# A sigmoid stage on two engines or on three: GpSimd takes the rounding and every third product

**Profiler page.** How to read it: one execution, slowest core, us unless ns; L and a number is a source line. 1 busy time by engine, 2 the same in 40 slices (tenths; PEclk the granted TensorE clock), 3 DMA queues, 4 the chain that set the end, 5 groups by cost and what they waited for, 6 DMA issues and landing times.

```text
span 930.9 us, 28085 instructions
## 1 busy us (share of the span) xinstructions
PE 836.9 (90%) x10526; PEld 638.9 (69%) x10527; DVE 624.3 (67%) x1389; ACT 498.1 (54%) x985; POOL 214.9 (23%) x179
## 2 busy tenths in 40 slices
PE   6999999995999988599689998999898999999993
PEld 5888888884444433244378886776566888888883
DVE  5677777787645999799866646566834656656562
ACT  4566666655444999588655536566532233233330
POOL 1000000000000000000000002755571456866665
PEclk9999999998999999799799999999999999999998
DMA  7416101020000000000024446346327857877773
GB/s 179 101 24 135 44 19 23 19 42 13 1 0 1 1 0 0 0 1 0 1 48 124 113 128 175 108 117 198 115 81 173 107 83 107 121 103 103 98 98 46
DMA packets 122065, 66.32 MB, mean 71 GB/s; under 512 B 90866, under 2 KB 115845, under 8 KB 121991
## 3 DMA queue, kind: packets, MB, share of 16 engines
q1 hardware_dynamic: 106094, 42.01, 22.1%
q0 software_dynamic: 15856, 23.27, 13.2%
q10 hardware_dynamic: 40, 0.01, 0.0%
HBM read 19.20 MB, written 28.27 MB: 51 GB/s over the span
## 4 chain that ended last, share of the span: by engine, by line
PE 54%; DVE 24%; issue 7%; ACT 7%; DMA 3%; POOL 2%; POOLq 1%; SPq 1%; ACTq 0%; DVEq 0%
PE ps L679 12%; PE ps L908 7%; PE ps L925 7%; PE ps L602 7%; DVE maxes L1434 6%; PE ps L705 5%; PE ps L799 4%; PE ps L785 3%; DVE big L1454 3%; PE ps L721 3%; PE ps L741 2%; POOL out L549 2%; ACT big L981 2%; DVE big L1311 2%; DVE cstate L1308 2%
## 5 line engine op out<-in xcount | busy, mean ns | idle before, releaser
L549 POOL DMA_INDIRECT out<-tmp,wt_l x78 | 125.1, 1604 | 96.3 <-issue 65.0
L1207 ACT ACTIVATE tmp<-ps,b_t 128x256 f32<-128x256 f32 x156 | 65.4, 470 | 145.3 <-PE ps L908 145.3
L503 POOL MEMSET wt_l<- 128x532 f16 x1 | 0.5, 541 | 554.1 <-PE ps L705 554.1
L679 PE MATMUL ps<-xh,wt_h 128*128 (+1 forms) x288 | 111.9, 388 | 16.5 <-DVE maxes L1434 9.5
L602 PE MATMUL ps<-big 128*128 128x64 f16 x3072 | 102.1, 194 | 16.1 <-DVE big L1316 15.1
L602 PEld LDWEIGHTS ps<-big 128*128 128x128 f16 x3072 | 95.2, 98 | 25.6 <-DVE big L1316 24.3
L908 PE MATMUL ps<-big 128*128 128x256 f16 x936 | 108.8, 273 | 3.9 <-issue 3.3
L679 PE MATMUL ps<-xh,wt_l 128*128 (+1 forms) x288 | 111.5, 387 | 0.0
L679 PE MATMUL ps<-xl,wt_h 128*128 (+1 forms) x288 | 111.3, 386 | 0.0
L1434 DVE TENSOR_REDUCE maxes<-big (+1 forms) x72 | 87.3, 1215 | 32.2 <-ACT big L1056 28.7
L925 PE MATMUL ps<-big 128*128 x936 | 108.4, 273 | 0.0
(11 more groups left out here) (249 smaller groups left out, 1606.6 us busy)
## 6 DMA issues: line engine op xcount, KB each, us to landing
tmp<-in_L_ffn_rw SPq DMA_DIRECT2D x16, 512.0 KB, 4.1
out<-xn SPq DMA_DIRECT2D x16, 256.0 KB, 4.0
rows<-wt_l POOLq DMA_DIRECT2D x1, 1862.0 KB, 10.0
xn<-in_x SPq DMA_DIRECT2D x2, 768.0 KB, 7.7
out<-tmp,wt_l POOLq DMA_INDIRECT x78
big<-in_L_cond_Wx SPq DMA_DIRECT2D x1, 1024.0 KB, 6.1
big<-in_L_cond_Wh SPq DMA_DIRECT2D x1, 1024.0 KB, 8.7
xn<-in_x SPq DMA_DIRECT2D x2, 512.0 KB, 5.8
```

The costliest lines, as they stand in the source:

```text
L549: pool.indirect_dma_start(out[:, :], bass.IndirectOffsetOnAxis(dst_i[:, at:at + 1], 0), yr[u][:, h * D:(h + 1) * D], None, bounds_check=T ...
L679: mm = pe.matmul(o, w[:, piece, k * P:(k + 1) * P], r[x][:, k, :, :], start=n == 0, stop=n == 5)
L1207: ins = act.activation(hfr[u % 2][:, ht * UROWS:(ht + 1) * UROWS], ps[:, 2 * (u % 2) + b, (ht % 2) * UROWS:(ht % 2 + 1) * UROWS], ACT.Gelu ...
```

**Old kernel.**

| what | value |
|---|---|
| median of 3 runs | 934.16 us (932.59 to 935.69) |
| profiled execution | 932.63 us, its span 930.9 us |
| busy in the span | PE 836.9 us, DVE 624.3 us, ACT 498.1 us, POOL 214.9 us |
| busy from 340 to 360 us, inside the sigmoid stage | DVE 20.00 us, ACT 18.45 us, PE 16.23 us, POOL 0.00 us |

**Reference program.**

```python
def act_qdq(x):                       # 16 bits, one scale for the whole tensor
    qmax = 2.0 ** (ACT_BITS - 1) - 1.0
    scale = jnp.maximum(jnp.max(jnp.abs(x)) / qmax, 1e-12)
    return jnp.clip(jnp.round(x / scale), -qmax - 1.0, qmax) * scale

def fixed_qdq_u16(x):
    scale = 1.0 / 65536.0
    return jnp.clip(jnp.round(x / scale), 0.0, 65535.0) * scale

x = act_qdq(x)
up = act_qdq(x @ lpbq_dequant(w_up).T)
gate = act_qdq(x @ lpbq_dequant(w_gate).T)
sig = fixed_qdq_u16(jax.nn.sigmoid(gate))
gate = act_qdq(gate * sig)
o = act_qdq(gate * up)
return o @ lpbq_dequant(w_down).T
```

**Modification.** GpSimd gets a loop over the 24 blocks. It clips the tanh at 1 - 2^-15 and adds 257; f32 numbers there have steps of 2^-15, so this rounds twice the sigmoid, with 256 added. For two blocks of three VectorE subtracts the 256 and multiplies by `gq` in one instruction. For every third block GpSimd subtracts the 256 itself and multiplies by an f32 copy of `gq`, which ScalarE writes into one of two places (`gf`). `gq` has four places instead of three, `gs` is gone. ScalarE rounds a block ahead of the tanh as before. VectorE takes the maximum of a product one block later than it did. The scale that stands for the sigmoid's step (`C_SG16`) changes from 1/65536 to 0.5.

```diff
-        gq = [tmp_i[:, i * BLOCK:(i + 1) * BLOCK] for i in range(3)]
-        gs = [tmp_u[:, (4 + i) * BLOCK:(5 + i) * BLOCK] for i in range(2)]
+        gq = [tmp_i[:, i * BLOCK:(i + 1) * BLOCK] for i in range(4)]
+        gf = [tmp[:, (2 + i) * BLOCK:(3 + i) * BLOCK] for i in range(2)]
...
+        def product_of(p):
+            return (gated_v, p - p // 3) if p % 3 else (gated_p, p // 3 + 1)
...
+            for p in range(BLOCKS):
+                at = big[:, p * BLOCK:(p + 1) * BLOCK]
+                pool.wait_ge(gate_t, p + 1)
+                shifted = pool.tensor_scalar(at, at, 1 - 2.0 ** -15, 257.0, ALU.min, ALU.add)
+                if p % 3:
+                    shifted.then_inc(gate_s, 1)
+                else:
+                    shifted.then_inc(gate_u, 1)
+                    pool.wait_ge(gate_u, 2 * (p // 3) + 1)
+                    pool.tensor_scalar(at, at, 256.0, None, ALU.subtract).then_inc(gate_u, 1)
+                    pool.wait_ge(gate_u, 2 * (p // 3) + 2)
+                    pool.wait_ge(gate_f, p // 3 + 1)
+                    pool.tensor_tensor(at, at, gf[p // 3 % 2], ALU.mult).then_inc(gated_p, 1)
...
-            def gate_sigma(p):
-                act.wait_ge(gate_t, p + 1)
-                act.activation(gs[p % 2], blk(p), ACT.Copy, bias=32768.0, scale=32768.0).then_inc(gate_s, 1)
-
-            gate_round(0)
-            gate_tanh(0)
             for p in range(BLOCKS):
-                if p >= 2:
-                    act.wait_ge(gated, p - 1)
+                if p == 0:
+                    gate_round(0)
                 if p + 1 < BLOCKS:
+                    if p >= 3:
+                        act.wait_ge(*product_of(p - 3))
                     gate_round(p + 1)
-                gate_sigma(p)
-                if p + 1 < BLOCKS:
-                    gate_tanh(p + 1)
+                gate_tanh(p)
+                if p % 3 == 0:
+                    if p >= 6:
+                        act.wait_ge(gated_p, p // 3 - 1)
+                    act.activation(gf[p // 3 % 2], gq[p % 4], ACT.Copy).then_inc(gate_f, 1)
...
             def gated_product(p):
-                dve.wait_ge(gate_s, p + 1)
-                dve.tensor_tensor(blk(p), gq[p % 3], gs[p % 2], ALU.mult).then_inc(gated, 1)
+                dve.wait_ge(gate_s, p - p // 3)
+                dve.scalar_tensor_tensor(out=blk(p), in0=blk(p), scalar=256.0, in1=gq[p % 4],
+                                         op0=ALU.subtract, op1=ALU.mult).then_inc(gated_v, 1)
...
             for p in range(BLOCKS):
-                gated_product(p)
+                if p % 3:
+                    gated_product(p)
                 if p + UP_LEAD < BLOCKS:
                     up_max(p + UP_LEAD)
-                gated_top(p)
+                if p:
+                    gated_top(p - 1)
+                if p == BLOCKS - 1:
+                    gated_top(p)
```

More of the change, by code:

```diff
@@ L259, in mixed_layers @@
         prep_v = sem("prep_v")
+        gate_f, gate_u = sem('gate_f'), sem('gate_u')
+        def product_of(p):
+            return (gated_v, p - p // 3) if p % 3 else (gated_p, p // 3 + 1)
         h_hi = sem("h_hi")
@@ L276, in mixed_layers @@
         gate_max = sem("gate_max")
-        gate_q, gate_t, gate_s, gated, gated_max = (
-            sem(s) for s in ("gate_q", "gate_t", "gate_s", "gated", "gated_max"))
+        gate_q, gate_t, gate_s, gated_v, gated_p, gated_max = (
+            sem(s) for s in ("gate_q", "gate_t", "gate_s", "gated_v", "gated_p", "gated_max"))
         up_q, gated_q, prod, prod_max = sem("up_q"), sem("gated_q"), sem("prod"), sem("prod_max")
@@ L1060, in gate_round @@
             def gate_round(p):
-                act.activation(gq[p % 3], blk(p), ACT.Copy, scale=col(C_IG)).then_inc(gate_q, 1)
+                act.activation(gq[p % 4], blk(p), ACT.Copy, scale=col(C_IG)).then_inc(gate_q, 1)
             def gate_tanh(p):
                 act.wait_ge(gate_q, p + 1)
-                act.activation(blk(p), gq[p % 3], ACT.Tanh, scale=col(C_SGH)).then_inc(gate_t, 1)
-            def gate_sigma(p):
-                act.wait_ge(gate_t, p + 1)
-                act.activation(gs[p % 2], blk(p), ACT.Copy, bias=32768.0, scale=32768.0).then_inc(gate_s, 1)
-            gate_round(0)
-            gate_tanh(0)
+                act.activation(blk(p), gq[p % 4], ACT.Tanh, scale=col(C_SGH)).then_inc(gate_t, 1)
             for p in range(BLOCKS):
-                if p >= 2:
-                    act.wait_ge(gated, p - 1)
+                if p == 0:
+                    gate_round(0)
                 if p + 1 < BLOCKS:
+                    if p >= 3:
+                        act.wait_ge(*product_of(p - 3))
                     gate_round(p + 1)
-                gate_sigma(p)
-                if p + 1 < BLOCKS:
-                    gate_tanh(p + 1)
+                gate_tanh(p)
[3 more added lines that the diff above has]
+                    act.activation(gf[p // 3 % 2], gq[p % 4], ACT.Copy).then_inc(gate_f, 1)
             act.wait_ge(m_step, 18)
@@ L1445, in _ @@
             mstep(dve.tensor_scalar(col(C_SGH), col(C_SG), 0.5, None, ALU.mult))
-            mstep(dve.tensor_scalar(col(C_SG16), col(C_SG), 1 / 65536.0, None, ALU.mult))
+            mstep(dve.tensor_scalar(col(C_SG16), col(C_SG), 0.5, None, ALU.mult))
             assert n_step == 9
@@ L1452, in gated_product @@
             def gated_product(p):
-                dve.wait_ge(gate_s, p + 1)
-                dve.tensor_tensor(blk(p), gq[p % 3], gs[p % 2], ALU.mult).then_inc(gated, 1)
+                dve.wait_ge(gate_s, p - p // 3)
+                dve.scalar_tensor_tensor(out=blk(p), in0=blk(p), scalar=256.0, in1=gq[p % 4],
+                                         op0=ALU.subtract, op1=ALU.mult).then_inc(gated_v, 1)
             def gated_top(p):
-                dve.wait_ge(gated, p + 1)
+                dve.wait_ge(*product_of(p))
                 abs_max(maxes[:, 3, p:p + 1], blk(p)).then_inc(gated_max, 1)
```

**Effect.** Slower: a run takes 7.5% more time than it did.

The kernel became slower: 1004.55 us median (1002.87 to 1007.8) against 934.0 us, a ratio of 1.075 with a 95% interval of 1.072 to 1.078. The profiled execution has a span of 1002.5 us, where it was 930.9.

The account below looks back on a forecast made before the run. VectorE was taken to bound the sigmoid stage. Eight products off it save 9.0 us, the longer start loses about 4.6, leaving 4 us (930 us); collisions were expected to take that: 934 us, range 926 to 945.

Parts of the forecast that it names:

- What bounds the stage before: In the sigmoid stage: VectorE, with three passes of 1.21 us overlapped to 1.13, 3.40 us a block; ScalarE just behind.
- GpSimd needs 6.8 us for three blocks and fits into VectorE's 9.0: In the changed sigmoid stage: four one-input passes at 1.13 us and a product at 2.26, some 7.3 us with waits.
- VectorE's products and GpSimd's passes collide, and the gain goes there: In the sigmoid stage: shared memory makes three blocks take 6.8 + 2 x 1.21 = 9.2 us, about 9.7 with waits.
- The start loses 4.6 us: At the sigmoid stage's start: VectorE's first own product waits behind GpSimd's first work, taking about 4.6 of the 9.0 us gained.
- The strongest slower way: In the sigmoid stage: GpSimd's passes take 10.2 us, pacing three blocks at 12.6 instead of 10.2; about 950 us; slower 0.38.

**Why the prediction was wrong.**

The prediction was 934 us, no change, within 926 to 945; measured were 1004.55 us against 934.0. The main cause: GpSimd's work for three blocks takes longer than the whole stage took for them before. Its rounding pass over 128 x 1024 elements, clip and addition in one instruction, takes 3.63 us by itself and 4.66 us when a product of VectorE has started just ahead of it. Three blocks are then 3.63 + 2 x 4.66 for the rounding, 2.78 for the subtraction and 2.34 for the product, 18.1 us, 18.5 with the gaps between the instructions, while the stage before took 10.2 us for three blocks. Eight times the difference of 8.3 us is 66 us; the stage as a whole grew by 69.4 us.

- *What bounds the stage before: VectorE, three passes a block, 3.40 us.* Right: in that stage VectorE's three kinds of passes waited 2.3 us in all. ScalarE was close behind. After the change VectorE's passes kept their 1.21 to 1.23 us, but it waited 76.2 us for GpSimd's rounding.
- *GpSimd needs 6.8 us for three blocks and fits into VectorE's 9.0.* This is the step that failed: even without collisions GpSimd needs 16.0 us. A one-input pass was priced at 1.13 us, from a memory set and a small cast on GpSimd (0.83 ns an element of a partition). Neither is arithmetic, and the set reads nothing. The subtraction, one operation, took 2.78 us, and the clip with the addition 3.63. With the clip left out the pass took 2.77 us and the kernel 965.44 us. The product, priced at 2.26 us as two passes, took 2.34; that this price held is luck, as the pass that it doubles was far too cheap. Why GpSimd's arithmetic is so much slower than its set and cast, no run shows. The Trainium skill bears on this price too: GPSIMD Engine Reference, 4.1 "Engine selection", calls one-input work on GpSimd "roughly line-rate". This case's passes, 2.78 and 3.63 us beside the 1.21 of VectorE's one-input maxima over the same size, do not agree, and the measurement decides.
- *VectorE's products and GpSimd's passes collide, and the gain goes there.* The mechanism was right and its size about right: priced at 1.21 us a product, it was 1.03. With VectorE's products left out every pass took 3.63 us and the stage shrank by 16.6 us: 15 collisions of 1.03 us, and 1.1 for the last product, behind the last pass. It explains about a quarter of the loss and not the rest. By the Trainium skill, SBUF — State Buffer, "Who interferes with whom", a VectorE instruction with two SBUF inputs contends with a GpSimd one that reads SBUF, and one with a single input outside the two-port modes does not. The trace agrees: products add 1.03 us, the maxima beside the passes add nothing.
- *The start loses 4.6 us, VectorE's first product coming 9.0 us after the scales, where it was 3.3.* It came at 315.61 us, 16.1 us after the last scale was ready. The chain was named rightly and sized with the same wrong price. The 3.3 was wrong as well: in the kernel before the first product started at 305.87 us, 5.5 us after its last scale.
- *The strongest slower way: passes half as dear again, GpSimd pacing the stage, 950 us.* The mechanism is what happened, but GpSimd's work for three blocks cost 2.4 times the guess without collisions (16.0 against 6.8 us), the rounding pass 3.2 times, and not one and a half.

That GpSimd's work as a whole sets the pace, and the rounding is the part that it cannot carry, is shown from both sides. With the rounding back on ScalarE, without the clip, and GpSimd still making every third product the kernel took 935.93 us, 1.0018 times the kernel before. With the rounding alone on GpSimd and every product on VectorE it took 972.03 us, at 4.74 us a block. So the rounding by itself costs about 38 us of the 70.6; the rest comes when the subtraction and the product are put on the same engine.

**What to carry to other kernels.**

Price work that moves to another engine by a row of that engine doing that kind of operation on that size; a memory set or a cast is no price for arithmetic, and where there is no such row the range has to be wide: here the guess was off by a factor of three. Then add up the new engine's whole round, with the collisions, against the round that it must stay within: here 18.5 us against 10.2. Relief for an engine that sets the pace is worth nothing if the helper's own round is longer. Where it is shorter, the next limit decides: with GpSimd making only every third product, VectorE's round fell only from 10.2 to 10.02 us, as one of its products took 2.19 us instead of 1.21 beside GpSimd's, and ScalarE, with the rounding and the f32 copies, had no idle time left.

**What the runs showed of the hardware.**

On GpSimd a one-input f32 pass over 1024 columns with one operation (2.78 us) took longer than a two-input product of the same size (2.34 us), and a second operation in the same instruction added 0.85 us. VectorE did a subtraction and a product in one instruction in 1.23 us, hardly more than the 1.21 that its plain product had taken before.

Who pays for a collision went with who started first. Where VectorE's product started 0.04 us ahead, GpSimd's pass took 1.03 us more; where the one-operation pass started 0.07 us ahead, VectorE's product took 2.05 us instead of 1.21, and the pass nothing more. The product did not have to wait for the whole pass, which ran 0.65 us beyond its end. "Issue order, not op shape, decides who blocks," as the Trainium skill has it in SBUF — State Buffer, "Who interferes with whom"; both cases agree with that. The number of the pass's operations changed together with the order, though, so these runs do not separate the two. Nor does every overlap cost time: a product that started 1.57 us into a one-operation pass took its 1.21 us, and the pass its 2.77.

The order differs because of the pass. VectorE's product starts 0.04 us after the end of the pass that it waits for in both kernels. The next pass starts 0.08 us after that end where passes have two operations; with one operation passes start 2.73 to 2.74 us apart, a little less than the 2.77 us that each takes. What makes them start so is open.
